# Final combine of two experts: second expert's weighting on ScalarE, its addition on TensorE, last store in two halves

**Profile.** How to read it: one execution, slowest core, us unless ns; L and a number is a source line. 1 busy time by engine, 2 the same in 40 slices (tenths; PEclk the granted TensorE clock), 3 DMA queues, 4 the chain that set the end, 5 groups by cost and what they waited for, 6 DMA issues and landing times.

```text
span 1143.0 us, 35293 instructions
## 1 busy us (share of the span) xinstructions
PE 826.5 (72%) x11777; PEld 640.2 (56%) x11788; DVE 651.0 (57%) x1923; ACT 510.9 (45%) x1290; POOL 525.8 (46%) x538
## 2 busy tenths in 40 slices
PE   3888886888875503888788888827788829899920
PEld 1566555555554402677666777725555519788810
DVE  5457556455543521556565565647788637666656
ACT  2555444344432312455444554435454226666623
POOL 1013735546434470555455545531766644444433
PEclk9999788887977655999889898978797859999965
DMA  6011211111111023433333333323231123222243
GB/s 192 21 31 35 63 37 52 43 44 58 40 48 48 29 79 91 80 74 79 74 75 80 71 84 77 86 84 124 88 122 40 40 83 66 56 52 55 51 135 104
DMA packets 136222, 79.73 MB, mean 70 GB/s; under 512 B 104386, under 2 KB 116841, under 8 KB 136128
## 3 DMA queue, kind: packets, MB, share of 16 engines
q1 hardware_dynamic: 122240, 51.76, 18.4%
q0 software_dynamic: 13312, 25.31, 7.0%
q10 hardware_dynamic: 576, 1.34, 0.4%
HBM read 33.12 MB, written 32.63 MB: 58 GB/s over the span
## 4 chain that ended last, share of the span: by engine, by line
PE 49%; issue 17%; DVE 13%; another core or an unknown queue 6%; SPq 4%; ACT 4%; POOL 3%; DMA 2%; ACTq 1%; DVEq 0%; POOLq 0%
PE avbank L1731 6%; PE proj L1731 5%; PE avbank L1584 5%; PE t L1712 3%; PE t L1571 3%; PE t L1710 3%; PE t L1711 2%; PE s L1710 2%; PE s L1711 2%; PE s L1712 2%; PE s L1534 2%; PE t L1776 2%; POOL xs L651 2%; ACT act_out L1354 2%
## 5 line engine op out<-in xcount | busy, mean ns | idle before, releaser
L710 POOL DMA_INDIRECT yt<-ysb,to_now x224 | 237.5, 1060 | 258.3 <-ACT ysb L1341 195.5
L651 POOL DMA_INDIRECT xs<-x1p,sidx x192 | 189.5, 987 | 194.7 <-ACT prob L1260 110.2
L940 DVE CAST h_hi<-act_out 128x512 bf16<-128x512 f32 x152 | 71.5, 470 | 149.1 <-ACT act_out L1354 127.0
L1710 PE MATMUL s<-xt,w_hi 128*128 128x256 bf16 x296 | 83.2, 281 | 51.3 <-DMA xt<-xs 46.2
L941 DVE TENSOR_TENSOR h_lo<-act_out,h_hi 128x512 bf16<-128x512 f32 x152 | 107.2, 705 | 5.2
L1260 ACT ACTIVATE prob<-t 128x384 f32<-128x384 f32 (+1 forms) x160 | 73.9, 508 | 78.1 <-PE t L1571 68.4
L1731 PE MATMUL avbank<-w_hi,h_hi 128*128 x448 | 90.5, 231 | 6.6 <-issue 4.2
L1731 PE MATMUL proj<-w_hi,h_hi 128*128 x448 | 83.6, 220 | 8.9 <-issue 5.5
L1731 PE MATMUL avbank<-w_hi,h_lo 128*128 x448 | 87.9, 229 | 2.6 <-issue 2.6
L1731 PE MATMUL avbank<-w_lo,h_hi 128*128 x448 | 87.8, 229 | 0.1
L1710 PE MATMUL t<-xt,w_hi 128*128 128x256 bf16 x296 | 82.8, 280 | 6.8 <-issue 6.8
(11 more groups left out here) (235 smaller groups left out, 2104.6 us busy)
## 6 DMA issues: line engine op xcount, KB each, us to landing
w_raw<-w_all SPq DMA_DIRECT2D x59, 256.0 KB
gat<-yt SPq DMA_DIRECT2D x8, 1024.0 KB, 5.4
gat<-yt SPq DMA_DIRECT2D x8, 512.0 KB, 4.1
yt<-ysb,to_now POOLq DMA_INDIRECT x224
xs<-tail_rows SPq DMA_DIRECT2D x24, 129.0 KB
xs<-x1p,sidx POOLq DMA_INDIRECT x192
out<-ow SPq DMA_DIRECT2D x8, 256.0 KB, 2.3
xt<-xs SPq DMA_TRANSPOSE x112, 2.8
```

Of the source, the lines that this page charges most:

```text
L651: pool.indirect_dma_start(out=xs[n][:, :], out_offset=bass.IndirectOffsetOnAxis(sidx[:, par, at:at + 1], 0), in_=x1p[:, par, t, k, :], in_ ...
L710: pool.indirect_dma_start(out=yt[n][:, :], out_offset=bass.IndirectOffsetOnAxis(to_now[:, u, s:s + 1], 0), in_=ysb[:, u, s, :], in_offset= ...
L940: ch.link(dve.tensor_copy(h_hi[:, par, c, :], act_out[:, par, c, :]))
L1710: pe.matmul(dst, w_h, xt[:, u, 0, :], start=True, stop=False)
```

**Old kernel.**

| | before |
|---|---|
| median of 3 runs | 1143.89 us (1141.8 to 1150.29) |
| profiled execution, its own time | 1144.87 us |
| span of that execution | 1143.0 us |
| mean granted TensorE clock | 0.857 |
| busy: PE / DVE / ACT / POOL | 72% / 57% / 45% / 46% |
| chain that ended last | PE 49%, issue 17%, DVE 13%, ACT 4% |
| store of a batch, `out<-ow`, 256 KB, issue to landing | 2.3 us (median of 8) |

**Reference program.**

```python
# x: (8, 512, 128) float32; rw: the two softmax weights of each row; eo: the experts' outputs
out = jnp.einsum('ne,nec->nc', combine, eo)   # rw[0] * eo[expert 0] + rw[1] * eo[expert 1]
x = _layernorm(x + out, axis=-1)              # biased variance, no gain, no offset
```

**Change tried.** For each batch, ScalarE multiplies the second expert's gathered rows by their weight, in place (`scale_second`), one batch ahead of the output activations. TensorE multiplies an identity with the residual rows and then with these weighted rows, both float32 128x512, into one PSUM bank, alternating between two banks (`final_rows`). VectorE adds the weighted first expert's rows to what is in the bank. The last batch's output is stored as two halves, the first after two of the four output activations. The semaphore `o_ready` is renamed `rows_in_bank` and used for both purposes; a wait of VectorE for `x1_kept` moves to TensorE.

```diff
+        final_bank = [proj[1], xbank]
...
# sync engine
-                sp.wait_ge(out_ready, b + 1)
-                sp.dma_start(out[b].rearrange("(t p) d -> p t d", p=P), ow[:, b % 2, :, :]).then_inc(o_stored[b % 2], 16)
+                if b < B - 1:
+                    sp.wait_ge(out_ready, b + 1)
+                    sp.dma_start(out[b].rearrange("(t p) d -> p t d", p=P), ow[:, b % 2, :, :]
+                                 ).then_inc(o_stored[b % 2], 16)
+            for half in range(2):
+                ts = slice(T // 2 * half, T // 2 * half + T // 2)
+                sp.wait_ge(out_ready, B + half)
+                sp.dma_start(out[B - 1].rearrange("(t p) d -> p t d", p=P)[:, ts, :], ow[:, (B - 1) % 2, ts, :]
+                             ).then_inc(o_stored[(B - 1) % 2], 16)
...
# VectorE, final_sums(b)
-                dve.wait_ge(gathered[1][b % FIN], 16 * (b // FIN) + 16)
                 if b >= 2:
                     dve.wait_ge(out_ready, b - 1)
-                for k in range(K1):
-                    for t in range(T):
-                        before = xres[:, b * T + t, :] if k == 0 else yf[:, par, t, :]
-                        ins = dve.scalar_tensor_tensor(out=yf[:, par, t, :], in0=gat1[:, b % FIN, t, k, :],
-                                                       scalar=wres[:, b * T + t, k:k + 1], in1=before,
-                                                       op0=ALU.mult, op1=ALU.add)
-                    if k < K1 - 1:
-                        ch.link(ins)
+                dve.wait_ge(rows_in_bank, B + b + 1)
+                for t in range(T):
+                    ins = dve.scalar_tensor_tensor(out=yf[:, par, t, :], in0=gat1[:, b % FIN, t, 0, :],
+                                                   scalar=wres[:, b * T + t, 0:1],
+                                                   in1=final_bank[par][:, t * D:(t + 1) * D],
+                                                   op0=ALU.mult, op1=ALU.add)
...
# ScalarE
+            def scale_second(b):
+                act.wait_ge(gathered[1][b % FIN], 16 * (b // FIN) + 16)
+                for t in range(T):
+                    ins = nc.scalar.activation(gat1[:, b % FIN, t, 1, :], gat1[:, b % FIN, t, 1, :], ACT.Identity,
+                                               scale=wres[:, b * T + t, 1:2])
+                ins.then_inc(weighted_in, 1)
...
+            scale_second(0)
             for b in range(B):
+                if b + 1 < B:
+                    scale_second(b + 1)
                 act.wait_ge(scaled, b + 1)
...
+                    if b == B - 1 and t == T // 2 - 1:
+                        ins.then_inc(out_ready, 1)
                 ins.then_inc(out_ready, 1)
...
# TensorE
+            def final_rows(b):
+                if b >= 2:
+                    pe.wait_ge(comb_done, B + b - 1)
+                pe.matmul(final_bank[b % 2][:, :], ident, xres[:, b * T:(b + 1) * T, :].rearrange("p t d -> p (t d)"),
+                          start=True, stop=False)
+                pe.wait_ge(weighted_in, B + b)
+                pe.matmul(final_bank[b % 2][:, :], ident, gat1[:, b % FIN, :, 1, :],
+                          start=False, stop=True).then_inc(rows_in_bank, 1)
...
+            pe.wait_ge(x1_kept, 2 * B)
+            for b in range(B):
+                final_rows(b)
```

More of the change, by code:

```diff
@@ L320, in program @@
          s_ready, max_done, nm_ready, nm_split, st_ready, exp_done, av_ready, ao_ready, nm_laid, v_zero,
-         o_ready, y_ready, var2_ready, rstd2_ready, x1_ready, x1_turned, x1_copied, x1_kept, x1_high, x1_low,
+         rows_in_bank, y_ready, var2_ready, rstd2_ready, x1_ready, x1_turned, x1_copied, x1_kept, x1_high, x1_low,
          keys_ready, wc_ready, gamma_ready, decay_ready, expd_ready,
@@ L329, in program @@
                 "s_ready max_done nm_ready nm_split st_ready exp_done av_ready ao_ready nm_laid v_zero "
-                "o_ready y_ready var2_ready rstd2_ready x1_ready x1_turned x1_copied x1_kept x1_high x1_low "
+                "rows_in_bank y_ready var2_ready rstd2_ready x1_ready x1_turned x1_copied x1_kept x1_high x1_low "
                 "keys_ready wc_ready gamma_ready decay_ready expd_ready "
@@ L572, in _ @@
                     load_outputs(1, b + FIN)
-                sp.wait_ge(out_ready, b + 1)
-                sp.dma_start(out[b].rearrange("(t p) d -> p t d", p=P), ow[:, b % 2, :, :]).then_inc(o_stored[b % 2], 16)
+                if b < B - 1:
[7 more added lines that the diff above has]
+                             ).then_inc(o_stored[(B - 1) % 2], 16)
             for par in range(2):
-                sp.wait_ge(o_stored[par], 8 * B)
+                sp.wait_ge(o_stored[par], 8 * B + 16 * par)
         @block.gpsimd
@@ L1059, in residual @@
             def residual(b):
-                dve.wait_ge(o_ready, b + 1)
+                dve.wait_ge(rows_in_bank, b + 1)
                 dve.scalar_tensor_tensor(out=y[:, :, :].rearrange("p t d -> p (t d)"),
@@ L1215, in _ @@
             expert_tiles(1)
-            dve.wait_ge(x1_kept, 2 * B)
             for b in range(B):
@@ L1596, in project_out @@
                                     start=True, stop=True)
-                ins.then_inc(o_ready, 1)
+                ins.then_inc(rows_in_bank, 1)
             def body(b, i, par, prev, nxt, nxt2):
```

**Predicted.** VectorE's 3.82 us a batch was taken as the bound, falling to about 3.5 us: 2.2 us won, 2.3 us lost in the first batch, at most 0.3 us from the store; 0 to -1 us beside 1143.9 gave 1143.5 us, range 1140 to 1149.

**After the run.** The kernel needs nearly the same time, 0.48% more.

| | before | after |
|---|---|---|
| median of 42 runs each | 1147.88 us (1136.04 to 1155.89) | 1152.5 us (1140.4 to 1163.11) |
| ratio to before | | 1.0048, 95% interval 1.003 to 1.0065 |
| span of the profiled execution | 1143.0 us | 1144.7 us |
| first gather's landing to the end of the span ("the stage") | 39.39 us | 45.05 us |
| busy in the stage, DVE / ACT | 29.01 / 13.17 us | 20.45 / 22.73 us |

A forecast was written before the change was run, and what follows sets the result against it.

The forecast's parts named there:

- The bound before: Behind the last expert tile, before the change: VectorE sets the pace, one batch following the next every 3.82 us.
- What VectorE is rid of: VectorE behind the last expert tile: one of two sets of four sums is taken away, 1.17 us of each batch.
- The pace afterwards: Batches behind the last expert tile, after the change: about 3.5 us each, 2.2 us won over seven periods.
- Three loops: Behind the last expert tile: limits of about 3.4, 3.3 and 3.4 to 3.6 us keep VectorE from reaching 2.65 us a batch.
- GpSimd and ScalarE: Scales and output activations alternate on one set of scales: about 1.7 plus 1.65 us, with semaphores about 3.4 us a batch.
- ScalarE's own work: ScalarE, each batch: four more activations of about 1.65 us beside the output activations, together 3.3 us.
- TensorE's own work: TensorE, each batch: two float32 products of 512 columns at 1.2 GHz, costing 3.4 to 3.6 us.
- TensorE's price: TensorE's two float32 products a batch: 3.4 to 3.6 us at granted clock 0.50, from 896 columns taking 3.33 us.
- The fill: First batch: rows pass ScalarE (1.65 us) and a product (1.75 us) before VectorE's remaining sums; 2.3 us lost once.
- The store in halves: Last batch's store: first half moves 0.8 us earlier, second still leaves after the fourth activation; at most some 0.3 us gained.
- The way in which it ends slower: TensorE stays at 1.2 GHz and products wait for ScalarE's weighted rows: some 5 us a batch, about 1152 us.

**Why the prediction was wrong.**

1143.5 us was forecast, no change, for a kernel measured at 1147.88 us before and 1152.5 us after: slower by 0.48%, and above the range (up to 1149 us). The forecast started from 1143.9 us, the median of the three executions known then, so some 4 us of the 9 us by which it missed are the difference between three executions and 42. The change itself was forecast to bring 0 to 1 us and cost some 5.5 us.

**The main cause.** ScalarE executes in program order, and the change puts the weighting of batch b + 2 right behind the output of batch b. That output needs batch b's scales from GpSimd, and batch b + 2 needs the weighting before TensorE, VectorE and GpSimd can, one after the other, get its scales ready. So a loop of 8.44 to 9.40 us closes over two batches, 4.2 to 4.7 us each, where VectorE alone needed 3.82 us. With the same instructions and the weighting one batch further ahead, a batch took 3.35 us and the last stage 38.11 us instead of 45.05 us (39.39 us before the change); with the weighting one batch less ahead it took 9.41 us and 80.67 us. In the three kernels ScalarE is busy for 22.7 to 22.8 us of that stage and VectorE for 20.4 us: only the order differs. The lower TensorE clock adds to it: 8.44 us is the round with the weighted product at 1.12 us, 9.15 and 9.40 us are rounds with 1.83 and 2.07 us. With the first batch's product, 2.07 us too, that is some 2.6 of the 5.66 us by which the stage grew, an estimate from these rows; the rest doesn't need the lower clock.

The Trainium skill, "Trainium Architecture — The Big Picture", section "Inside one NeuronCore", says that each engine has its own instruction stream and meets the others only through semaphores. These runs agree: ScalarE's weighting had its input long since, and waited for nothing but its turn behind an output that it has nothing to do with.

**The steps, one by one.**

- *The bound before.* VectorE set the pace with 3.82 us a batch. Right: first sums of successive batches stood 3.82 us apart in the profile before.
- *What VectorE is rid of.* 1.17 us a batch. Right, nearly: the four remaining sums take 1.12 us, and its busy time in the stage fell from 29.01 to 20.45 us, 1.07 us a batch.
- *The pace afterwards, "about 3.5 us a batch: over seven periods 2.2 us won".* This is the step that failed. Three loops were looked at, each within an engine or between two: GpSimd and ScalarE, ScalarE's own work, TensorE's own work. The fourth, through all four engines in ScalarE's order, was not. Seven periods took 30.36 us, 4.34 us each, so 3.41 us were lost instead of 2.2 us won. Of the three that were looked at, the 3.4 us of the loop of GpSimd and ScalarE was right by itself: it is the 3.35 us seen once the weighting ran two batches ahead. ScalarE's added work was put at 1.65 us a batch and took 1.26 to 1.28 us.
- *TensorE's price, two products at a granted clock of 0.50, 3.4 to 3.6 us together.* The row it was taken from (896 columns in 3.33 us) would give 3.8 us for 1024 columns in proportion; products that followed each other at the lower level began 1.71 to 1.87 us apart, so the figure fits that level. The level didn't last, and this wasn't the bound. With the change the clock averaged 0.73 in the stage; a product took 1.02 to 1.13 us with the clock up and 1.83 to 2.07 us at the lower level. With the residual product left out, the stage didn't shrink but grew to 46.67 us. Only the weighted product is on the path, and there at the lower clock it costs up to 1 us more.
- *The fill, 2.3 us lost once.* Right: 3.38 us later to VectorE's first sum, less 1.19 us saved on the last batch, 2.2 us. Two errors cancel in it, which is luck: the weighting was put at 1.65 us and took 1.28 us, the product at 1.75 us and took 2.07 us. With batch 0 done as before the change and the others weighted two batches ahead, the stage was 1.6 us shorter than with all of them two ahead.
- *The store in halves, at most 0.3 us.* It brought nothing that shows: alone on the kernel before, the end came 6.82 us after the last output activations began, against 6.81 us. The 0.4 us less wait for the store became 0.4 us more wait at the end of the block.
- *The way in which it ends slower, "some 5 us a batch: about 1152 us", if products also wait for ScalarE's weighted rows.* The time is nearly that of the measurement by luck: it was reckoned as 8 us more than 1143.9 us, and 5.5 us more than 1147.88 us was measured. It was given a chance of 0.03 for over 1%, and lay outside the range. Its mechanism is half of the true one: the products did wait for the weighted rows, yet through ScalarE's order and whether or not TensorE was at 1.2 GHz, and the two products didn't add up: the residual one ran ahead. With filler products keeping TensorE's clock up a round still took 8.44 us.

The sum that explains the result is then +3.38 (first batch) + 3.41 (seven periods) - 1.19 (last batch's sums) + 0.06 (the end) = +5.66 us, beside 0.48% of 1147.88 us, 5.5 us.

The Trainium skill, "Perfetto Trace Analysis", section "Optimizing Scalar/DVE Operations", says that moving work to ScalarE may make sense where VectorE is saturated. VectorE was (14.36 of 15.3 us busy), and the stage got longer as the weighting was first ordered; two batches ahead, and with batch 0 left on VectorE, the kernel reached a ratio of 0.9949 (0.9912 to 0.9987), so the trace agrees only with the order put right. The same page's section "Optimization Strategy" reads a gap that repeats as a possible shortage of buffers. Here VectorE's gap of 2.5 to 3.1 us came with every second batch, and neither `gat1` (four batches) nor the two PSUM banks were changed by the run that closed it.

**What to carry to other kernels.**

When work moves to an engine that already has a place in a batch's chain, write down that engine's program order and follow each loop that closes through it, over as many batches as the work runs ahead: the sum of all links divided by that number is a lower bound of the period, however idle every engine is. Here 8.45 us over two batches was more than the 3.82 us of the engine that was to be relieved; an extra batch of lead costs no work, needed no further buffer (`gat1` holds four batches), and took 6.94 us off. The first batch's longer way is paid once in any case, and in a stage of only eight batches it took 2.2 us of what could be won.

**What the runs showed of the hardware.**

- TensorE's mean granted clock in the stage was 0.50 with one product a batch, 0.73 with two, 0.84 with filler products between them. With two products it was also 0.56 where the weighting ran no batch ahead and 0.77 where it ran two ahead. With half of TensorE's work left out, each remaining product took 1.91 to 2.05 us, where 1.12 us was seen with the clock up, and the stage was 1.6 us longer.
- In the kernel with filler products, some 8 us of them ended 5 us before the first product that mattered (1101.01 to 1106.09, with 1 us of work between), and that one still took 2.08 us. The granted clock was 1.00 up to 1104 us and 0.50 from 1105 us on; TensorE had done nothing since 1102.03 us.
- Four sums that read the PSUM bank took 1.12 us, and four that read only SBUF 1.14 us: taking one operand from PSUM cost VectorE nothing that shows.
- A weighting activation (scale only) took 384 ns and four followed each other within 1.26 to 1.28 us; one with bias and scale from SBUF took 478 ns, and four took 1.65 us.
- A store of 128 KB landed 1.8 us after its issue, one of 256 KB after 2.3 us. The Trainium skill, "DMA: Bandwidth & Descriptors", section "Anatomy of one DMA — SWDGE (gpsimd) path", puts some 2.0 us down to set-up and completion whatever the size, for another way of issuing; these stores agree in kind, as half the bytes save only 0.5 us, but not in size: the one of 128 KB landed in less than 2.0 us.
